# Rows of differences spread on chip through hubs, two VectorE chains of 1024 tokens, and a min-max clamp on GpSimd

### Which function is being tuned?

```python
def reference(x, adj, ...):
    x = x + gnn(layernorm(x), adj)
    x = x + ffn(layernorm(x))

gnn:  agg = epsilon * x + einsum('bnm,bmd->bnd', adjacency, x)
      out = silu(rmsnorm(agg @ W1 + b1)) @ W2 + b2
ffn:  xf = x.reshape(T, D)
      t = jnp.max(xf[:, None, :] + Wt[None, :, :], axis=-1) + bt      # tropical product, [T, 1024]
      cvx = jnp.max(t[:, :, None] * sl_cvx + of_cvx, axis=-1)         # 8 pieces
      ccv = jnp.min(t[:, :, None] * sl_ccv + of_ccv, axis=-1)
      trop = s * cvx + (1.0 - s) * ccv
      g = sigmoid(xf @ Wg + bg)
      fused = g * trop + (1.0 - g) * gelu(xf @ Wc + bc)
      out = fused @ Wd + bd
```

### What does the change do?

The copies of the odd rows in HBM go. A hub tile takes 8 rows of differences at a time from HBM, once for each of 16 groups of 8 partitions; from there a second transfer, on chip, spreads one row to all partitions. VectorE has two chains of 1024 tokens (four runs, and a fifth of 512), and the ring of rows has 5 places of 1024. GpSimd's rows come through hubs too, its clamp is one instruction of minimum and maximum with a huge number as the first bound, and all of its 256 features are done in the tropical stage. The down-projection weights are loaded at the start of the feed-forward stage, since the output tiles of ScalarE now use that space.

```diff
-VW = 512
-V_CHAINS = 4
-COPIES = 16
-COPY_SHIFT = 1088
-ROW_RING = 9
-ROWS_EARLY = 8
+V_CHAINS = 2
+PORTS = 16
+FAN = P // PORTS
+HUBS = 2
+ROW_RING = 5
 T_RING = 4
-G_ROWS = 2
-G_BUFFERS = 2
+G_TILES = 2
+G_RING = 4
+G_HUBS = 2
+HUGE = 3.4028234663852886e38
...
-    G_LATE = 20
     def __init__(self, tokens, feature_tiles):
         assert (tokens, feature_tiles) == (2 * BLOCK, 8)
         b0, b1 = 0, BLOCK
         self.a_runs = ((0, b0, BLOCK), (1, b0, BLOCK), (0, b1, BLOCK))
-        self.v_runs = (((2, 3), b0), ((2, 3), b0 + VW), ((2, 3), b1), ((1, 2), b1 + VW), ((1,), b1))
-        self.g_run = (3, b1 + VW, VW)
-    def v_chains(self, r):
-        return 2 * len(self.v_runs[r][0])
+        self.v_runs = ((2, b0, BLOCK), (3, b0, BLOCK), (1, b1, BLOCK), (2, b1, BLOCK), (3, b1, BANK))
+        self.g_run = (3, b1 + BANK, BANK)
     def v_tile(self, r, g):
-        return 2 * self.v_runs[r][0][g // 2] + g % 2
+        return 2 * self.v_runs[r][0] + g
     def v_passes(self, nq):
-        return [(r, q, g) for r in range(len(self.v_runs)) for q in range(nq) for g in range(self.v_chains(r))]
...
-        self.row = sb("row", [P, ROW_RING, VW])
+        self.row = sb("row", [P, ROW_RING, BLOCK])
...
+        self.hub = sb("t_hub", [P, HUBS, BLOCK])
+        self.aout = [self.wd[:, g * self.FT // 2:(g + 1) * self.FT // 2].rearrange("p f d -> p (f d)") for g in range(2)]
+        self.vout = [self.xT[:, 1, g] for g in range(V_CHAINS)]
...
+    def load_hub(self, eng, c):
+        chunks = self.D // 2 // FAN
+        _, begin, width = self.plan.v_runs[c // chunks]
+        at = c % chunks * FAN
+        odd = self.dx_d.rearrange("(q two) t -> two q t", two=2)[1, at:at + FAN, begin:begin + width]
+        eng.dma_start(self.hub[:, c % HUBS, 0:width], odd.unsqueeze(0).to_broadcast([PORTS, FAN, width]))\
+            .then_inc(self.hub_in[c % HUBS], 16)
     def load_row(self, eng, k):
         nq = self.D // 2
-        _, begin = self.plan.v_runs[k // nq]
-        width = VW
-        at = k % nq * self.T + begin
-        src = self.dxv_d[:, at:at + width].unsqueeze(1).to_broadcast([COPIES, P // COPIES, width])
-        dst = self.row[:, k % ROW_RING, 0:width]
-        eng.dma_start(dst, src).then_inc(self.row_in[k % ROW_RING], 16)
-    def store_row_copies(self, eng, j):
-        half, w = P // 2, STEP
-        rows = self.dxv_d[:, 0:self.D // 2 * self.T].rearrange("n (q t) -> q n t", t=self.T)
-        for c in range(self.DH):
-            eng.dma_start(rows[c * half:(c + 1) * half, :, j * w:(j + 1) * w],
-                          self.ndx[1:P:2, c * w:(c + 1) * w].unsqueeze(1).to_broadcast([half, COPIES, w]))\
-                .then_inc(self.dxv_out, 16)
+        width = self.plan.v_runs[k // nq][2]
+        c = k // FAN
+        if k % FAN == 0:
+            eng.wait_ge(self.hub_in[c % HUBS], (c // HUBS + 1) * 16)
+        src = self.hub[k % FAN:P:FAN, c % HUBS, 0:width].unsqueeze(1).to_broadcast([PORTS, FAN, width])
+        eng.dma_start(self.row[:, k % ROW_RING, 0:width], src).then_inc(self.row_in[k % ROW_RING], 16)
...
-                def first_rows(begin, end):
-                    sp.wait_ge(s.dxv_out, DH * 16 * (BLOCK // STEP))
-                    for k in range(begin, end):
-                        s.load_row(sp, k)
...
-    g_row = 9.3 * GW + 900
...
+    g_row = 2.3 * G_TILES * GW + G_TILES * (1.45 * GW + 20) + 60
...
+                def load_ghub(c):
+                    src = s.dx_d[c * FAN:(c + 1) * FAN, G_BEGIN:G_BEGIN + GW].unsqueeze(0).to_broadcast([PORTS, FAN, GW])
+                    sp.dma_start(ghub[:, c % G_HUBS], src).then_inc(ghub_in[c % G_HUBS], 16)
+                def load_grow(d):
+                    c = d // FAN
+                    if d % FAN == 0:
+                        sp.wait_ge(ghub_in[c % G_HUBS], (c // G_HUBS + 1) * 16)
+                    src = ghub[d % FAN:P:FAN, c % G_HUBS].unsqueeze(1).to_broadcast([PORTS, FAN, GW])
+                    sp.dma_start(grow[:, d % G_RING], src).then_inc(grow_in[d % G_RING], 16)
                 s.store_parts(sp, T // STEP - 1)
-                for k in range(ROWS_EARLY, XR):
+                sp.wait_ge(s.dx_out, 16 * (T // STEP))
+                for c in range(HUBS):
+                    s.load_hub(sp, c)
+                sp.wait_ge(s.xT_out, 16 * (T // STEP))
+                for c in range(G_HUBS):
+                    load_ghub(c)
+                for k in range(XR):
                     s.load_row(sp, k)
...
-                f0 = plan.g_run[0] * 2
-                pool.tensor_copy(s.gwt[:], s.wt[:, f0:f0 + 2]).then_inc(gwt_done, 1)
-                pool.wait_ge(gwt_done, 1)
-                for d in range(G_EARLY):
-                    s.g_move(pool, d)
-                    for g in range(2):
-                        s.g_maximum(pool, d, g)
+                first = s.wt[:, 2 * G_PAIR:2 * G_PAIR + G_TILES, 0:1].to_broadcast([P, G_TILES, GW])
+                for d in range(D):
+                    pool.wait_ge(grow_in[d % G_RING], (d // G_RING + 1) * 16)
+                    if d > 0:
+                        pool.wait_ge(g_maxed, d * G_TILES)
+                    src = grow[:, d % G_RING].unsqueeze(1).to_broadcast([P, G_TILES, GW])
+                    pool.tensor_tensor(grun[:], first if d == 0 else grun[:], src, ALU.add).then_inc(g_moved, 1)
+                    for g in range(G_TILES):
+                        if d < D - 1:
+                            pool.wait_ge(g_moved, d + 1)
+                            pool.tensor_scalar(grun[:, g], grun[:, g], HUGE, s.wt[:, 2 * G_PAIR + g, d + 1:d + 2],
+                                               ALU.min, ALU.max).then_inc(g_maxed, 1)
...
-                    if v_before(p) >= 0:
-                        pe.wait_ge(v_maxed, v_before(p) + 1)
-                    product(vchain[g], vwt[:, n % 2, q % UQ, g, :], begin, u, VW, 0, q == 0, v_summed)
+                    _, begin, width = V_RUNS[r]
+                    if bank == 0:
+                        if q % UQ == 0 and g == 0:
+                            if q == 0:
+                                operand_there(begin, width)
+                            pe.wait_ge(vwt_in[n % 2], (n // 2 + 1) * 16)
+                        if p >= V_CHAINS:
+                            pe.wait_ge(v_maxed, p - V_CHAINS + 1)
+                    product(vchain[g], vwt[:, n % 2, q % UQ, g, :], begin, u, width, bank, q == 0, v_summed)
...
-        G_STEP = 5
-        G_EARLY = D - s.plan.G_LATE
-        G_TILE = (NI - 1, s.plan.g_run[0] * 2)
...
+                for g in range(2):
+                    sp.wait_ge(s.a_out[g], len(s.plan.a_runs) * 16)
+                sp.dma_start(wd[:], io["L0_ffn_Wd"].rearrange("(c p) f -> p c f", p=P)).then_inc(ld_wd, 16)
...
-                def g_part(k):
-                    d = G_EARLY + k // 3
-                    if k % 3 == 0 and d < D:
-                        s.g_move(pool, d)
-                    elif d < D - 1:
-                        s.g_maximum(pool, d, k % 3 - 1)
-                def g_parts(i, f, begin, end):
-                    for k in range(begin, end):
-                        g_part((i * FT + f) * G_STEP + k)
                 for i in range(NI):
                     for f in range(FT):
-                        g_parts(i, f, 0, G_STEP - 1)
                         if i > 0 or f > 0:
                             add_last(i - (f == 0), (f - 1) % FT)
-                        g_parts(i, f, G_STEP - 1, G_STEP)
...
```

More of the change, by code:

```diff
@@ L217, in load_t @@
                 eng.wait_ge(self.a_out[f % 2], (r + 1) * 16)
[L218 to L222, removed]
+        for r, (pair, begin, _) in enumerate(self.plan.v_runs):
+            if (pair, begin // BLOCK) == (f // 2, i):
+                eng.wait_ge(self.v_out[f % 2], (r + 1) * 16)
         pair, begin, _ = self.plan.g_run
@@ L230, in load_xT @@
     def load_xT(self, eng, i):
+        if i > 0:
+            for g in range(V_CHAINS):
+                eng.wait_ge(self.v_out[g], len(self.plan.v_runs) * 16)
         eng.dma_start(self.xT[:, i % 2], self.xT_d.rearrange("(c p) t -> p c t", p=P)[:, :, i * BLOCK:(i + 1) * BLOCK])\
@@ L336, in stage_gnn @@
         C3 = DH + 1
-        dwf = s.row[:, 0:6].rearrange("p r b -> p (r b)").rearrange("p (f d) -> p f d", d=D + NQ)
+        dwf = s.row[:, 0:3].rearrange("p r b -> p (r b)").rearrange("p (f d) -> p f d", d=D + NQ)
         wpart = sb("p_part", [P, PARTS, C3, F], BF16)
-        wrest = s.row[:, 6:8].rearrange("p r b -> p (r b)")
+        wrest = s.row[:, 3]
         sig = sb("p_sig", [P, 2, FT])
@@ L1191, in _, with order_products, __init__ @@
                 lowest(NI - 1)
-def order_products(a_chains, v_chains):
+def order_products(a_products, v_products):
     to_pe, from_pe = 170.0, 200.0
     class Side:
-        def __init__(self, name, chains, width, price):
-            self.name, self.chains, self.width, self.price = name, chains, width, price(width)
+        def __init__(self, name, products, price):
```

(103 more changed lines are left out.)

67 lines of the change are left out of this document (10 added, 57 removed).

### What does the profiler show before the change?

The page is one execution under the profiler, slowest core; times in us unless marked ns, Lnnn a source line. Parts: engine busy times, 40 slices in busy tenths (PEclk is TensorE's granted clock), DMA queues, the critical chain, the costliest instruction groups (busy, mean ns, idle before and its releaser), DMA issues. The chain is left out here.

```text
span 2221.0 us, 22198 instructions; the slowest of 8 cores (2198.6 to 2221.0 us)
## 1 busy us (share of the span) xinstructions
PE 1904.9 (86%) x6838; PEld 689.6 (31%) x6838; DVE 2038.8 (92%) x2899; ACT 1778.4 (80%) x1990; POOL 1580.2 (71%) x920
## 2 busy tenths in 40 slices
PE   5788479998999899988998989898998877877789
PEld 4667122222222222222222222222222111333346
DVE  6897479999999999989998989999998999899998
ACT  3555489999999999989998989899998400777786
POOL 5655099998999998998898988998992000556721
PEclk9999699999999999999999999999999755899999
DMA  6375978886669998878878777998999755344635
GB/s 130 83 216 170 227 136 155 137 146 146 149 145 146 164 144 150 143 150 146 159 140 133 155 158 149 144 134 146 147 149 221 203 172 151 89 92 114 123 85 123
DMA packets 221319, 326.04 MB, mean 147 GB/s; under 512 B 39296, under 2 KB 95872, under 8 KB 221056
## 3 DMA queue, kind: packets, MB, share of 16 engines
q1 hardware_dynamic: 214800, 306.80, 69.7%
q0 software_dynamic: 6400, 17.83, 4.4%
HBM read 267.67 MB, written 39.06 MB: 138 GB/s over the span
## 5 line engine op out<-in xcount | busy, mean ns | idle before, releaser
L1462 DVE SCALAR_TENSOR_TENSOR t_vchain<-row,cut,t_vchain 128x512 f32<-128x512 f32 x2286 | 1532.4, 750 | 90.8 <-DMA row<-dxv_scratch 62.8
L1442 ACT ACTIVATE t_achain<-t_achain 128x1024 f32<-128x1024 f32 x1530 | 1409.7, 1107 | 72.3 <-PE t_achain L1391 71.7
L1391 PE MATMUL t_achain<-xop,awt 128*128 128x512 bf16 x3072 | 948.5, 390 | 87.5 <-PEq L425 3.8
L1391 PE MATMUL t_vchain<-xop,vwt 128*128 128x512 bf16 x2304 | 840.2, 403 | 90.7 <-DVE t_vchain L1462 76.3
L209 POOL TENSOR_SCALAR t_grun<-t_grun,t_gwt 128x512 f32<-128x512 f32 x510 | 812.0, 1604 | 24.4
L203 POOL TENSOR_TENSOR t_grun<-t_grun,t_grow 128x1024 f32<-128x1024 f32 x255 | 606.7, 2379 | 308.5 <-POOLq L1315 213.4
L1391 PEld LDWEIGHTS t_achain<-xop,awt 128*128 128x128 bf16 x3072 | 187.7, 98 | 753.6 <-ACT t_achain L1442 704.0
L1391 PEld LDWEIGHTS t_vchain<-xop,vwt 128*128 128x128 bf16 x2304 | 228.4, 99 | 472.0 <-DVE t_vchain L1462 210.0
L1843 ACT ACTIVATE f_piece<-f_t,dif 128x1024 f32<-128x1024 f32 x48 | 57.7, 1233 | 164.5 <-PEq L1315 147.0
L1714 PE MATMUL f_chain<-f_t,diag 128*128 128x512 f32 x192 | 103.8, 667 | 50.4 <-ACT f_chain L1822 29.8
L1849 ACT ACTIVATE f_piece<-f_t,coef 128x1024 f32<-128x1024 f32 x96 | 114.9, 1232 | 0.0
(11 more groups left out here) (133 smaller groups left out, 1083.9 us busy)
## 6 DMA issues: line engine op xcount, KB each, us to landing
row<-dxv_scratch SPq DMA_DIRECT2D x640, 256.0 KB, 11.7
t_grow<-dx_scratch SPq DMA_DIRECT2D x128, 512.0 KB, 12.6
dxv_scratch<-n_dx SPq DMA_DIRECT2D x16, 1024.0 KB, 9.3
f_t<-t_scratch SPq DMA_DIRECT2D x16, 512.0 KB, 7.6
f_cvx<-f_ccv POOLq DMA_DIRECT2D x15, 512.0 KB, 4.6
f_cl<-f_gate POOLq DMA_DIRECT2D x15, 512.0 KB, 4.6
t_scratch<-t_vout SPq DMA_DIRECT2D x18, 256.0 KB, 8.8
dxs_scratch<-n_part SPq DMA_DIRECT2D x24, 128.0 KB, 3.7
```

Of the source, the lines that this page charges most:

```text
L1391: mm = pe.matmul(chain[:, lo:hi], weights, xop[:, u * HALF // UNIT, begin + lo:begin + hi], start=first, stop=True, skip_group_check=True)
L1442: act.activation(chain, chain, ACT.Relu).then_inc(a_relued, 1)
L1462: dve.scalar_tensor_tensor(chain, x, cut, chain, ALU.max, ALU.max).then_inc(v_maxed, 1)
```

### How long did it take before?

| | |
|---|---|
| median of 3 runs | 2200.91 us (2200.42 to 2215.78) |
| span of the profiled execution, slowest core | 2221.0 us |
| spans of the 8 cores | 2198.6 to 2221.0 us |
| VectorE busy | 2038.8 us, 92% |
| TensorE busy | 1904.9 us, 86% |
| ScalarE busy | 1778.4 us, 80% |
| GpSimd busy | 1580.2 us, 71% |
| q1 hardware DMA queue | 306.80 MB, 69.7% of 16 engines |

### What did the forecast say?

The prediction took ScalarE's 1415 us of passes to bound the tropical stage and VectorE to pace the feed-forward stage. 2201 less 30 (tropical) less 45 (feed-forward) gave 2126 us, range 2070 to 2225.

### Faster or slower?

The kernel now needs 8.0% more time.

The changed kernel took 2385.79 us (median of 4 runs, 2365.36 to 2393.06) against 2202.43 us before: ratio 1.080, 95% interval 1.074 to 1.086. It is slower by about 183 us, where 75 us less were predicted. The profiled execution has a span of 2391.3 us (2221.0 before). Now and then an execution of any kernel runs some per cent longer at a lower clock on one die, and such executions are left out of every comparison here.

What follows compares the result with a forecast made beforehand.

Steps and rivals of the forecast that it cites:

- the prediction's rival: Tropical stage: rows of 415 MB at 250 GB/s take 1660 us instead of 1480, kernel about 2335 us; chance 0.20.
- The step that failed: Tropical stage transfers: on-chip reads in packets of 4 KB would beat 250 GB/s, with 295 GB/s needed.
- The compute side: Tropical stage: VectorE's passes fall from 1544 to 1400 us, ScalarE's 1415 us then bound it; about 30 us shorter.
- The fear that two chains leave VectorE too little slack: Tropical stage: two chains instead of four give VectorE less slack against TensorE, so some 3% of waits are kept.
- GpSimd's part: Tropical stage: all 256 GpSimd steps, at 5.4 us each, make 1380 us and would just fit.
- The feed-forward term: Feed-forward stage: without GpSimd's last 20 steps there, VectorE's slowed instructions get quicker, saving 45 us.

### Why was the prediction wrong?

**The main cause: transfers, as in the prediction's rival, but by the partitions they read.** The changed kernel takes 8% longer because its spread on chip reads from 16 partitions, 8 apart, each 8 times for one transfer. That way the DMA engines, full from the start of the tropical stage to nearly its end, move 241 GB/s (from 500 to 1300 us), and VectorE waits 336 us for rows. With 32 source partitions, 4 apart and read 4 times each (hubs of 4 rows, in rings of 3), the same kernel moves 357 GB/s and takes 1999 us instead of 2386, though it brings 46 MB more. With every partition copying its own hub partition and nothing else changed, it moves 322 GB/s and takes 2046 us; with VectorE's rows loaded only at the start, and their reloads left out, it takes 1970 us.

**The step that failed.** "I expect reads from on-chip memory, in packets of 4 KB, to do better than that: 295 GB/s are needed." This was the prediction's answer to its own rival, that transfers would bind the tropical stage at 250 GB/s. It took these 250 GB/s from a stretch of 40 us in which the rows came from HBM, and held the on-chip source for quicker, with no row to show it. It is slower or quicker by the partitions that are read, which the prediction never looked at ("stage" is the time from VectorE's first to its last chain pass, 1631 us in the kernel before):

| sources of a spread | reads of each | stage rate, 500 to 1300 us | stage |
|---|---|---|---|
| 16, 8 apart (the change) | 8 | 241 GB/s | 1816 us |
| 16, 7 apart | 8 | 254 GB/s | 1731 us |
| 32, in the lower 64 partitions | 4 | 236 GB/s | 2019 us |
| 128, own partition, for VectorE, 16, 8 apart, for GpSimd | 1 and 8 | 264 GB/s | 1671 us |
| 32, 4 apart, for VectorE, 16, 8 apart, for GpSimd | 4 and 8 | 287 GB/s | 1665 us |
| 128, own partition, both engines | 1 | 322 GB/s, not full | 1462 us |
| 32, 4 apart | 4 | 357 GB/s | 1452 us |

Neither the number of sources nor their place orders this table alone. The Trainium skill, SBUF — State Buffer, section "Door 1: The DMA port swizzle", states that a partition's number decides through which of 16 ports transfers reach it, by bits 2 to 4 and bit 6, and that partitions 0 to 63 reach only 8 of them. The trace agrees on the lower half: 236 against 357 GB/s. An estimate from that page's map counts the reads of one transfer that fall on its busiest port: 16 for the change, 16 for 7 apart (two sources share a port somewhere, at 8 reads each), 16 for the lower half, 8 for 32 sources 4 apart and 8 for own partitions. That is the order of the table: the three slow forms stand at 16, both quick ones at 8, and the two mixed ones between. The number of ports reached alone wouldn't do, as by the same estimate 7 apart reaches 14 or 15 of the 16 and moved only 254 GB/s. No run here shows the ports themselves, so this last step is an inference that fits every run, not a thing shown.

**The rival's total came near partly by luck.** It put 415 MB of rows at 250 GB/s, so 1660 us of tropical stage instead of 1480, and 2335 us in all; the rate was near (241 GB/s) and so was the total (2386 us). But the stage took 1816 us, as the bytes were 430 MB, weights and stores included, and the rate 234 GB/s over the whole of it (246 to 2079 us), and the stage before took 1631 us and not 1480. The two errors cancel in the difference, 186 us where the rival had 180. From 1631 us its own 1660 would have made about 30 us more, and a kernel of some 2185 us. Its chance of 0.20 was small: 295 GB/s were needed, and no slice of 55.5 us of the page before moved more than 227.

**The compute side was mis-sized, in the cautious direction.** The prediction priced VectorE's passes at 1400 us and let the stage shorten by only 30. The price was right: with the reloads of VectorE's rows left out the stage takes 1422 us, 25.7 of them waits, which leaves 1396. But the end of VectorE's work in the kernel before was read at about 1775 us. ScalarE's last pass starts at 1742.9 us there, VectorE's at 1889.6 us, 1631 us after its first; the prediction's own 1544 us of passes and 90.8 us of waits make 1635. At 1422 us for the stage the compute side could have given 209 us (the 91 us of VectorE's waits before among them) and not 30. The fear that two chains leave VectorE too little slack was unfounded, as those 25.7 us of waits show.

**GpSimd's part.** The prediction said that all 256 of GpSimd's steps would fit into the tropical stage. They did, with room: the maximum, 1558 ns in the middle of that stage before, became a min-max clamp at 687 ns, so a step costs (599.1 + 344.7) / 255 = 3.7 us and not 5.4. At that pace it also asks for rows faster; what this adds to the load wasn't tried.

**The feed-forward term, 45 us.** The prediction took 45 us off because GpSimd's last 20 steps would no longer run beside VectorE in the feed-forward stage. The mechanism was right. With those steps moved into the tropical stage of the kernel before, and nothing else changed, the feed-forward stage falls by 52 us and the kernel to 0.982 of its time. The Trainium skill, SBUF — State Buffer, section "Who interferes with whom", states that a VectorE instruction with two SBUF inputs contends with a GpSimd instruction that reads SBUF, while one with at most one SBUF input, outside the two-port modes, doesn't. The trace agrees: L1951, an instruction of VectorE's on the pieces with two SBUF inputs, takes 2554 ns beside GpSimd and 1279 ns without, and VectorE's chain passes, with one SBUF row and one PSUM chain, take 744 to 758 ns each, with GpSimd busy for 725 of 800 us. L1961 has two SBUF inputs as well and keeps its 1272 ns, but it isn't beside GpSimd at all: in every tile GpSimd's steps are over when it starts. One tile of the kernel before (start, duration, idle time before):

```profile
1957.15 2.68 POOL L203 TENSOR_TENSOR t_grun<-t_grun,t_grow 128x1024 f32<-128x1024 f32 x1
1957.37 3.56 DVE L1951 SCALAR_TENSOR_TENSOR f_ccv<-f_t,coef,f_piece 128x1024 f32<-128x1024 f32 x1
...
1964.13 2.36 POOL L203 TENSOR_TENSOR t_grun<-t_grun,t_grow 128x1024 f32<-128x1024 f32 x1
1967.49 1.27 DVE L1961 SCALAR_TENSOR_TENSOR f_ccv<-f_ccv,coef,f_piece 128x1024 f32<-128x1024 f32 x1
...
1973.66 0.88 POOL L1650 DMA_DIRECT2D f_cl<-f_gate  x1 [7.18 <-DVE f_gate L1919]
```

In the changed kernel only 15 us of it arrived on the slowest core: TensorE's granted clock there was 0.81 (a mean between its levels of 1.2 and 2.4 GHz), it was busy for 305.41 of 311.80 us and set the pace. In the same execution two other cores had 0.98 and 0.99 and took 274.6 and 274.7 us for the stage, so the clock was worth 37 us. It doesn't go with the kernel: with 16 sources 7 apart the stage took 271 us at 1.00, with own partitions for both spreads 314 us at 0.80. Why a core gets the one or the other isn't settled.

### What carries over to other kernels?

When a broadcast moves from HBM into SBUF, the source has to be spread as carefully as the destination: count how often one transfer reads each partition and over which partitions the sources lie, and try twice as many sources at half the reads before giving up the scheme; here this took the tropical stage from 1816 to 1452 us. Twice as many at half the reads are not enough in the wrong place: with all 32 in the lower 64 partitions it took 2019 us. Full DMA queues mean a limit, not which one: compare GB/s at full share between kernels. And when several engines stand behind one in-order TensorE, add up what all of them ask of the queues at their new pace, and read the stage's end from the last instruction of the engine that ends last.

### What did the runs show of the hardware?

- At full DMA share the rate depended on the source partitions: two kernels with 32 sources read 4 times each, and the same bytes and packets, moved 236 GB/s (share 0.98) with the sources in the lower 64 partitions and 357 GB/s (share 0.99) with them 4 apart over all 128.
- A fifth of the bytes, read from 16 partitions 8 apart, lowered the rate of all from 357 to 287 GB/s. With VectorE's reloads left out, GpSimd's spread from the same 16 partitions landed in 2.9 us, against 7.3 us in the changed kernel: a slow form needn't show while the engines are idle.
- The feed-forward stage, the same work in each kernel without GpSimd's steps in it, took 271 to 275 us at a granted TensorE clock of 0.98 to 1.00, 282 us at 0.93 and 309 to 314 us at 0.80 to 0.82, also between cores of one execution.
- On GpSimd, 128x512 in f32, minimum-then-maximum with two operations took 687 ns where the single maximum took 1558 ns (both in the tropical stage and in place).
- Two VectorE chains of 1024 columns ran as smoothly as four of 512 beside ScalarE's two: 99% of the stage busy (1402.9 of 1422 us, with the reloads left out).
